# A small GpSimd memset behind every fetch and gather of a graph network's layers

### What does this kernel compute?

```python
def _L0_gnn_ref(h, src, dst, W1, b1, W2, b2, gamma, beta, eps):
    neigh = segment_sum(h[src], dst, num_segments=100000)
    x = relu(((1 + eps[0]) * h + neigh) @ W1 + b1) @ W2 + b2
    x = (x - mean(x, 0)) * rsqrt(var(x, 0) + 1e-5) * gamma + beta
    return h + relu(x)

def _rgcn_layer(x, src, dst, etype, w_rel, w_root, bias):      # three times; relu after the first two
    seg = dst * 50 + etype
    s = segment_sum(x[src], seg, n * 50) / maximum(segment_sum(1, seg, n * 50), 1)
    return einsum("nrd,rde->ne", s, w_rel) + x @ w_root + bias # w_rel is block diagonal in layers 0 and 1

x = layernorm(x + _L0_gnn_ref(x, ...))
x = layernorm(x + _L1_gnn_ref(x, ...))
```

### Which lines change?

Behind each of the 8 fetches of a slot tile and each of the 8 gathers of a chunk, GpSimd sets a spare tile of 128x64 f32 to zero. Nothing reads the tile. Each memset raises a semaphore of its own by one and waits until the memset ahead of it has raised it.

```diff
+        spare = sb("spare", [P, D])
...
-        s_pad = sem("pool_pad")
+        s_pad, s_pause = sem("pool_pad"), sem("pool_paused")
...
+            pauses = [0]
+
+            def pause():
+
+                pool.wait_ge(s_pause, pauses[0])
+                pool.memset(spare[:, :], 0.0).then_inc(s_pause, 1)
+                pauses[0] += 1
+
...
                             in_offset=bass.IndirectOffsetOnAxis(ap=lidx[:, j * T + k:j * T + k + 1], axis=0),
                             bounds_check=EP - 1, oob_is_err=False).then_inc(fetched[b], 16)
+                        pause()
...
                             in_offset=bass.IndirectOffsetOnAxis(ap=addr_i[:, g * T + k:g * T + k + 1], axis=0),
                             bounds_check=NS - 1, oob_is_err=False).then_inc(got[b], 16)
+                        pause()
```

### What did one profiled run look like?

How to read it: one execution, slowest core, us unless ns; L and a number is a source line. 1 busy time by engine, 2 the same in 40 slices (tenths; PEclk the granted TensorE clock), 3 DMA queues, 4 the chain that set the end, 5 groups by cost and what they waited for, 6 DMA issues and landing times. The chain is left out here.

```text
span 3424.5 us, 32161 instructions
## 1 busy us (share of the span) xinstructions
PE 1797.6 (52%) x7615; PEld 1261.3 (37%) x7615; DVE 1882.1 (55%) x6697; ACT 671.4 (20%) x1283; POOL 2422.8 (71%) x2387
## 2 busy tenths in 40 slices
PE   0594986751455356776444676644456665443000
PEld 0241433321333235555333455533345554332000
DVE  7763854442666465444666444466644445666331
ACT  0241333320111113222111222211112221111000
POOL 8777777777666326776776777677767776774776
PEclk9997997865666666667777667677767777775555
DMA  5785885321333535453433444343323432221110
GB/s 178 192 266 175 254 261 155 102 86 33 108 108 97 185 132 160 138 145 97 110 86 82 122 138 142 123 107 86 86 86 116 119 111 71 62 61 53 46 46 20
DMA packets 345178, 406.13 MB, mean 119 GB/s; under 512 B 120640, under 2 KB 188189, under 8 KB 344349
## 3 DMA queue, kind: packets, MB, share of 16 engines
q1 hardware_dynamic: 221200, 266.26, 25.4%
q10 hardware_dynamic: 48524, 88.23, 7.4%
q0 software_dynamic: 75264, 49.58, 7.0%
HBM read 266.41 MB, written 183.65 MB: 131 GB/s over the span
## 5 line engine op out<-in xcount | busy, mean ns | idle before, releaser
L1384 POOL DMA_INDIRECT wide<-dst_rows,lidx x744 | 762.3, 1025 | 350.5 <-issue 225.2
L1396 POOL DMA_INDIRECT gath<-msg_rows,addr_i x600 | 614.2, 1024 | 218.4 <-issue 193.3
L1636 PE MATMUL bank<-ident,vr 128*128 128x128 f32 (+1 forms) x392 | 98.1, 399 | 443.5 <-DVE vr L827 443.5
L1431 ACT ACTIVATE lns<-lns,const 128x8 f32<-128x8 f32 (+1 forms) x255 | 75.8, 297 | 1254.4 <-DVE lns L810 1253.3
L965 DVE SCALAR_TENSOR_TENSOR vr<-vr,keep,gath 128x64 f32<-128x64 f32 x597 | 171.7, 288 | 223.3 <-DMA gath<-msg_rows,addr_i 204.5
L1348 POOL DMA_INDIRECT slot_rows<-wide,addr_i x200 | 206.4, 1032 | 111.0 <-issue 55.6
L1411 POOL DMA_INDIRECT out_dram<-vr,last_i x200 | 206.4, 1032 | 98.2 <-issue 60.7
L949 DVE TENSOR_TENSOR ring_d<-bank,inv 128x256 f32<-128x256 f32 x186 | 78.4, 424 | 315.1 <-PE bank L1803 312.0
L1642 PE MATMUL bank<-bias,pick 128*128 128x512 bf16 x321 | 165.0, 514 | 156.6 <-ACT aT L1482 143.3
L1340 POOL DMA_INDIRECT rec<-node_table,srci x200 | 194.5, 973 | 63.9 <-issue 63.9
L1791 PE MATMUL bank<-ident,wide 128*128 128x128 f32 x372 | 83.1, 363 | 295.6 <-DMA wide<-dst_rows,lidx 283.4
(11 more groups left out here) (279 smaller groups left out, 4400.3 us busy)
## 6 DMA issues: line engine op xcount, KB each, us to landing
xr<-in_x_dram SPq DMA_DIRECT2D x101, 256.0 KB, 4.1
node_hid<-aT ACTq DMA_DIRECT2D x97, 256.0 KB, 5.2
tile_w<-rel_all SPq DMA_DIRECT2D x248, 97.5 KB
rel_w<-tile_w SPq DMA_DIRECT2D x93, 260.0 KB
wide<-slot_rows SPq DMA_DIRECT2D x93, 256.0 KB
msg_rows<-ring_d SPq DMA_DIRECT2D x93, 256.0 KB, 3.8
xr<-node_hid SPq DMA_DIRECT2D x87, 256.0 KB, 3.8
out_dram<-orow SPq DMA_DIRECT2D x87, 256.0 KB
```

The costliest lines, as they stand in the source:

```text
L1384: pool.indirect_dma_start(out=wide_flat[b][:, k * D:(k + 1) * D], out_offset=None, in_=dst_rows[l][:, :], in_offset=bass.IndirectOffsetOnA ...
L1396: pool.indirect_dma_start(out=gath[b][:, k * D:(k + 1) * D], out_offset=None, in_=msg_rows[:, :], in_offset=bass.IndirectOffsetOnAxis(ap=a ...
L1636: ins = pe.transpose(dest[:, j * p:(j + 1) * p], rows[0:p, j * P:(j + 1) * P], ident[0:p, 0:p])
```

### How fast was the old version?

| | us |
|---|---|
| median of 3 runs | 3425.49 (3423.72 to 3431.84) |
| profiled execution | 3426.28 |
| span in its profile | 3424.5 |
| TensorE busy in the span | 1797.6 (52%) |
| VectorE busy | 1882.1 (55%) |
| ScalarE busy | 671.4 (20%) |
| GpSimd busy | 2422.8 (71%) |

### Did it help?

The edit cost 1.4% of the run time.

With the change the kernel takes 3471.84 us (median of 6 runs, 3469.32 to 3475.82) where the kernel before takes 3424.6 us on the same chips: a ratio of 1.0138, 95% interval 1.0125 to 1.0151, or 47 us slower.

What follows compares the result with a forecast made beforehand. GpSimd was taken to set the pace through all fetches and gathers; 1344 memsets at 0.148 us (199 us) plus some 40 us between fetch and memset gave 3425 + 239 = 3664 us, range 3525 to 3840 us.

Steps and rivals of the forecast that it cites:

- the direction: Whole kernel: forecast slower, about 7%, with chance 0.89; faster was given 0.04 and same 0.07.
- What bounds the kernel: First fetch of layer 0 to last gather of layer 2: GpSimd sets the pace, about 1.33 us per fetch or gather.
- The memset's length: Each of 1344 added memsets of 128x64 f32 on GpSimd: 0.148 us, in sum 199 us.
- If it runs in full and the 0.30 us follow it as before: Between fetches or gathers: each memset adds its full 0.148 us, with the 0.30 us of issue still behind it; 199 us.
- the 0.03 us added for the change between the two: Between fetch and memset on GpSimd: an estimated 0.03 us for each memset, some 40 us in all.
- part of the memset hides under the 0.30 us: Rival, between fetches or gathers: 0.08 us left per memset, 108 us, kernel 3533 us; no chance of its own given.
- a memset wholly within the gap: Strongest way to not slower: memset fits within the 0.30 us before the next fetch, leaving 3425 us; same 0.07.
- Issue: GpSimd's 0.30 us waiting for nothing before each next gather; 225.2 us before fetches, 193.3 us before gathers.
- The wait on the memset ahead should be met long before: Each memset's wait on GpSimd: already met, since a whole fetch lies between; no time was added for it.

### Why the direction was right and the size was not

The main cause of the 47 us, as far as the runs show it, is in two parts: the memsets themselves cost 28 us, and the wait of each on the one ahead costs 19 us. With the same memsets, of which only one in sixteen waited, the kernel took 3453.2 us against 3425.3 before; the remaining 19 us of the change's 47 went with the waits. The whole of it lies where it was looked for: from the first fetch of layer 0 to the last gather of layer 2 the trace is 45.4 us longer, of 46.3 us in the span. The direction was partly luck: a memset of the 0.148 us that were forecast would hardly have lengthened the step, as shown below, and the wait had been priced at nothing.

**What bounds the kernel: right.** GpSimd set the pace from the first fetch of layer 0 to the last gather of layer 2, and little of a longer step was absorbed: with memsets of 256 columns, 0.16 us longer than those of the change, the step grew from 1.33 to 1.49 us and the kernel to 3672.93 us, while its waits for DMAs before fetches and gathers were 13 us shorter than before the change.

**The memset's length: nearly right.** 0.148 us was forecast and 0.168 measured. By the forecast's sum the 0.02 us are worth 27 us; by the rule below they are nearly all that a memset costs.

**The step that failed: "If it runs in full and the 0.30 us follow it as before", together with the 0.03 us added for the change between the two.** This made each memset cost 0.18 us, 239 us in all. The 0.30 us of idle time ahead of a fetch don't follow the memset; they run from the end of the fetch before, and the memset lies in them. Behind a memset the next fetch waits only some 0.16 us. So the gap between two fetches is the larger of 0.30 us and the memset plus 0.16 us. Three lengths show it: with 1, 64 and 256 columns the memset took 0.118, 0.168 and 0.328 us and the gap was 0.30, 0.33 and 0.49 us. At 64 columns the memset sticks out of the old gap by 0.025 us (mean gap 0.305 us before, 0.330 with the change and with few waits), not by 0.18; with 0.148 us it would have been some 0.005 us, an estimate by the same rule. Over the 1337 steps with a usual gap 0.025 us make 33 us. In the trace of the kernel with few waits the six long waits for DMAs and at the start of a stage are 3 us shorter in return and the fetches and gathers 1 us longer, 31 us in all. Its profiled execution was the slowest of five, and the median gave 28.

**The rival "part of the memset hides under the 0.30 us" was the right one, mis-sized.** It was priced at 0.08 us left, or 108 us; 0.025 us were left. Its limit, a memset wholly within the gap and no change in time, was real too, and near: memsets of one column without semaphore or wait gave 3425.67 us, ratio 1.0004. The open question was whether idle time ahead of an instruction belongs to that instruction or to the one before it. The kernel before has no memset between two fetches, so its trace could not tell. "Issue" only says that no wait is seen; to add to it a new instruction's whole length was to assume the worst case, and to give it as the likeliest.

**"The wait on the memset ahead should be met long before": true for the engine, not for its queue.** In the usual step the wait costs nothing: with memsets of one column the step is 1.30 us with the wait or without it. But GpSimd's queue, the register and issuing instructions that run ahead of the engine, stood at the wait: in the usual step its next instruction came 0.04 us after the end of the memset that it waited for. Before the change it ran 16.2 us ahead of the engine, some twelve steps; with a wait on the memset just ahead 1.45 us were left, about one step. The queue is held up at twelve fixed places of the program, where it needs 2.5 or 2.9 us for a step in place of 1.30, in the kernel before as well. Under a lead of 16.2 us these hold-ups cost nothing. Under one of 1.45 us twelve steps took 1.3 to 1.6 us longer, 18 us in all, for memsets of 1, 64 and 256 columns alike. Without waits, with a lead of 8.1 us, no step was long; with the wait on the memset two back and 2.75 us of lead nine were left, at 0.33 us each. So the wait did not make the hold-ups but took away the lead that hid them.

What holds the queue up at these places was not shown. The Trainium skill (Runtime: NRT & Kernel Launch, Instruction fetch mechanics) says that an engine refills its instructions in blocks of 256 while it runs, mostly hidden. With the three instructions of a step seen in the trace that would be every 85 steps, and with the two of the kernel before every 128, both estimates from that page. The runs speak against it as the cause: the twelve lie 94 to 152 steps apart, at the same fetches and gathers with two instructions a step and with three, and of the transfers of instructions that the traces record none falls into one of the twelve hold-ups before, and one does with the change.

### What carries over to other kernels?

Before a new instruction is priced, find out whether the idle time around it is tied to the instruction ahead or to the one behind: a short operation between two software DMAs may cost only what sticks out of the gap that is there anyway. Read the price from start to start, since busy time rose here by 221 us (2422.8 to 2644.0) for 47 us of time. And a wait on the instruction just ahead may cost though the engine never stands at it, as it keeps the queue from running ahead, and hold-ups that the lead had hidden come out; put it some uses back, or on one instruction in sixteen, where the data allow it.

### What did the runs show of the hardware?

Two indirect DMAs of 128 rows in a row on GpSimd stand 0.30 us apart, and neither a bare semaphore instruction nor a memset of 0.118 us between them changes that. A memset on GpSimd took 0.118 us for 1 column, 0.168 for 64 and 0.328 for 256, about 0.8 ns for each column on top of a fixed part. GpSimd's queue ran 16.2 us ahead of the engine in the kernel before, 8.1 us with a memset behind each fetch and few waits or none, and 1.45 us where each memset waited for the one ahead. It was held up at the same twelve places in every run, by some 1.2 us at three and 1.6 us at nine. A wait on the memset one step back made these visible at full length; one on the memset two back left 0.33 us at the nine and nothing at the three.
